# Experts' down weights brought by SyncE's transfers, scatters limited to four in flight, three gathers a sequence

## The diff under test

SyncE's program gets a new function `place_down`, which transfers a job's down weights and bias where ScalarE copied them, and runs it for each routed job behind the row load and the up weights of the job after it. ScalarE's `place_down` and its schedule go. A scatter waits for the landing of the one four before it, on four semaphores. In the retention part GpSimd issues three gathers a sequence and VectorE combines three, over 20 sequences, where it was four over 15.

```diff
+IN_FLIGHT = 4
...
-def down_schedule(jobs):
...
+    def place_down(sp, job):
+
+        for at, s in enumerate(job["sets"]):
+            e = sp.value_load(table[0:1, job["entry"] + at:job["entry"] + at + 1], min_val=1, max_val=NE)
+            if s >= 2:
+                sp.wait_ge(y_taken, users[s - 2][0]["n"] + 1)
+            if s % 2:
+                wait_first_rows(sp, job["layer"])
+            for i, part in enumerate((w_hi, w_lo)):
+                sp.dma_start(w_down[s % 2][:, i, :].bitcast(F32), part[:, ds(e, 1), HID:].squeeze(1).bitcast(F32))\
+                  .then_inc(down_ready[s % 2], 16)
+            sp.dma_start(bias_down[s % 2][:], biases[:, ds(e, 1), CH:CH + 1].squeeze(1)).then_inc(down_ready[s % 2], 16)
+
     def sync_jobs(sp, layer):
-        for job in of_layer[layer]:
-            if job["routed"]:
+        routed = [job for job in of_layer[layer] if job["routed"]]
+        for job, earlier in zip(routed + [None], [None] + routed):
+            if job:
                 load_job(sp, job)
                 place_up(sp, job)
+            if earlier:
+                place_down(sp, earlier)
...
-            if job["routed"]:
-                pe.wait_ge(down_ready, job["sets"][-1] + 1)
+            for s in job["sets"]:
+                pe.wait_ge(down_ready[s % 2], 48 * (s // 2 + 1))
...
-        def place_down(s):
...
-            for i, part in enumerate((w_hi, w_lo)):
-                act.activation(w_down[s % 2][:, i, :], part[:, ds(e, 1), HID:].squeeze(1), ACT.Copy)
-            act.activation(bias_down[s % 2][:], biases[:, ds(e, 1), CH:CH + 1].squeeze(1), ACT.Copy).then_inc(down_ready, 1)
...
         for k in range(BLOCKS):
+            if k >= IN_FLIGHT:
+                pool.wait_ge(scattered[half][k % IN_FLIGHT], 16 * (BLOCKS * layer // IN_FLIGHT + k // IN_FLIGHT))
             pool.indirect_dma_start(m["x_slot_rows"][half], slots_of(half, k), xn[:, half * HALF + k // 2, :], None)\
-                .then_inc(scattered[half], 16)
+                .then_inc(scattered[half][k % IN_FLIGHT], 16)
...
-                for k in spread(gathers(0, 1), 2 * b + p - 1, 0, 2) if p in (1, 2) else ():
-                    ffn["combine"](dve, k)
+                if p in (1, 3, 5):
+                    for k in gathers(0, 1)[3 * b + p // 2:3 * b + p // 2 + 1]:
+                        ffn["combine"](dve, k)
...
-                for k in gathers(0, 1)[4 * (b + 1) + place:4 * (b + 1) + (4 if place == 2 else place + 1)]:
+                for k in gathers(0, 1)[3 * b + 4 + place:3 * b + 5 + place]:
                     ffn["pool_gather"](pool, k)
```

More of the change, by code:

```diff
@@ L112, in ffn_programs @@
     routed_jobs = [job for job in jobs if job["routed"]]
-    users, down_slots = set_users(jobs), down_schedule(jobs)
+    users = set_users(jobs)
     x, w_hi, w_lo, ident = m["x"], m["w_hi"], m["w_lo"], m["ident"][:]
@@ L171, in ffn_programs @@
     m["x_turned"] = x_turned
-    up_ready, down_ready = [sem(f"up_ready{i}") for i in range(UP_SETS)], sem("down_ready")
+    up_ready, down_ready = [sem(f"up_ready{i}") for i in range(UP_SETS)], [sem(f"down_ready{i}") for i in range(2)]
     up_done, gelu_done, hi_done, lo_done = sem("up_done"), sem("gelu_done"), sem("hi_done"), sem("lo_done")
@@ L175, in ffn_programs @@
     rows_done, y_stored, x_updated = sem("rows_done"), m["y_stored"], sem("x_updated")
-    scattered, gathered, combined = [sem(f"scattered{i}") for i in range(2)], m["gathered"], sem("combined")
+    scattered = [[sem(f"scattered{i}_{j}") for j in range(IN_FLIGHT)] for i in range(2)]
+    gathered, combined = m["gathered"], sem("combined")
     STATS = 2 * SUB
@@ L187, in up_weights_at, with wait_scattered, wait_first_rows @@
         return 48 * (s // UP_SETS + 1)
-    def norms_over(layer):
-        return {"scattered": 16 * BLOCKS * (layer + 1), "turned": JOBS * layer + TILES * layer + HALF_TILES}
+    def wait_scattered(engine, layer, half):
+        for landed in scattered[half]:
+            engine.wait_ge(landed, 16 * BLOCKS * (layer + 1) // IN_FLIGHT)
+    def wait_first_rows(engine, layer):
+        wait_scattered(engine, layer, 0)
+        engine.wait_ge(x_turned, JOBS * layer + TILES * layer + HALF_TILES)
     def gathers(layer, half):
@@ L241, in load_job @@
             sp.wait_ge(x_turned, routed_jobs[ordinal - 2]["n"] + 1)
-        sp.wait_ge(scattered[job["half"]], 16 * BLOCKS * (job["layer"] + 1))
+        wait_scattered(sp, job["layer"], job["half"])
         sp.dma_start(xj[ordinal % 2][:], rows_of(m["x_slots"], job)).then_inc(x_loaded[ordinal % 2], 16)
@@ L252, in place_up @@
             if s % UP_SETS == 2:
-                sp.wait_ge(scattered[0], norms_over(job["layer"])["scattered"])
-                sp.wait_ge(x_turned, norms_over(job["layer"])["turned"])
+                wait_first_rows(sp, job["layer"])
             for i, part in enumerate((w_hi, w_lo)):
@@ L496, in hidden @@
                 last.then_inc(gelu_done, 1)
[L497 to L500, removed]
         def take_y(job):
@@ L504, in take_y @@
             act.wait_ge(down_half, 2 * n + 2)
-            if job["routed"]:
-                act.wait_ge(down_ready, job["sets"][-1] + 1)
+            for s in job["sets"]:
+                act.wait_ge(down_ready[s % 2], 48 * (s // 2 + 1))
             if not job["first"]:
@@ L537, in scalar_jobs @@
         take_y(mine[-2])
-        for s in down_slots.get(mine[-1]["n"] + 1, ()):
-            if users[s][0]["layer"] == layer:
-                place_down(s)
         if mine[-2]["routed"]:
```

## What the kernel has to compute

```python
def moe(x):                                   # x: 8192 x 128
    shared = gelu(x @ Wfc_s + bfc_s) @ Wproj_s + bproj_s
    probs = softmax(x @ Wr)
    topk_p, topk_i = top_k(probs, 2)
    gate = scatter(topk_p / topk_p.sum(-1, keepdims=True), topk_i)   # 8192 x 8
    for e in range(8):
        h = gelu(x @ Wfc[e] + bfc[e]) @ Wproj[e] + bproj[e]
        routed = routed + h * gate[:, e:e + 1]
    return shared + routed

def retention(x):                             # 16 heads, key width 8, value width 16
    q, k, v = split_heads(x @ W_qk + b_qk), x @ W_v + b_v
    scores = (q @ k.T) * decay_mask
    scores = scores / clip(abs(scores).sum(-1, keepdims=True), 1.0, 50000.0)
    ret = scores @ v
    ret = ret * rsqrt(mean(ret * ret) + EPS)
    return ((x @ W_g + b_g) * ret) @ W_o + b_o

x = x + 0.5 * moe(layernorm(x))
x = x + retention(layernorm(x))
x = x + 0.5 * moe(layernorm(x))
```

## The kernel as it stood

| | before |
|---|---|
| median of 3 runs | 1512.48 us |
| profiled execution: time, span | 1511.53 us, 1509.7 us |
| busy TensorE, VectorE, ScalarE, GpSimd | 83%, 72%, 67%, 60% |
| routed jobs of layer 0, 300 to 400 us: busy TensorE, ScalarE | 97.37 us, 84.33 us |
| the same stretch: share of the DMA engines, GB/s | 0.61, 188 |
| routed jobs of layer 1, 1300 to 1400 us: busy TensorE, ScalarE | 96.81 us, 83.82 us |
| the same stretch: share of the DMA engines, GB/s | 0.70, 210 |
| retention with gathers, 600 to 700 us: busy TensorE, GpSimd | 84.16 us, 80.65 us |
| retention without, 800 to 900 us: busy TensorE, GpSimd | 91.41 us, 60.67 us |

### One profiled run, no edit

How to read it: one execution, slowest core, us unless ns; L and a number is a source line. 1 busy time by engine, 2 the same in 40 slices (tenths; PEclk the granted TensorE clock), 3 DMA queues, 4 the chain that set the end, 5 groups by cost and what they waited for, 6 DMA issues and landing times.

```text
span 1509.7 us, 31375 instructions
## 1 busy us (share of the span) xinstructions
PE 1254.2 (83%) x10776; PEld 994.3 (66%) x10776; DVE 1087.9 (72%) x2282; ACT 1011.3 (67%) x1837; POOL 910.5 (60%) x716
## 2 busy tenths in 40 slices
PE   5699999999993888878899998669979997999900
PEld 5488777888772566656666666548867876787700
DVE  7778785667884888888888886576658664788732
ACT  1486578888881878777888888127647885888600
POOL 2578157824672588878566555537831874466476
PEclk9999999999996999999999999559989998999955
DMA  9522266656763555545444442001134664577222
GB/s 295 180 86 72 83 192 198 224 168 202 210 192 113 181 167 157 160 157 159 152 158 154 156 157 70 6 13 46 43 131 134 219 205 145 186 209 233 77 79 75
DMA packets 230590, 220.55 MB, mean 146 GB/s; under 512 B 32032, under 2 KB 173856, under 8 KB 230432
## 3 DMA queue, kind: packets, MB, share of 16 engines
q1 hardware_dynamic: 171808, 163.99, 34.0%
q0 software_dynamic: 16384, 33.59, 7.8%
q10 hardware_dynamic: 42240, 20.98, 4.7%
HBM read 81.96 MB, written 85.98 MB: 111 GB/s over the span
## 4 chain that ended last, share of the span: by engine, by line
POOL 22%; PE 19%; issue 13%; DVE 5%; ACT 4%; DMA 2%; ACTq 0%; POOLq 0%; DVEq 0%; SPq 0%
POOL x_slots L859 10%; POOL ret_ssum L1467 5%; POOL ring L871 5%; PE psum L1074 3%; PE psum L1059 2%; PE psum L1040 1%; DMA ring<-y_slots,slot 1%; PE psum L391 1%; PE psum L392 1%; PE psum L393 1%; PE psum L372 1%; ACT ffn_h L495 1%; DVE ret_masked L1345 1%; PE psum L1116 1%; PE psum L374 1%
## 5 line engine op out<-in xcount | busy, mean ns | idle before, releaser
L859 POOL DMA_INDIRECT x_slots<-ffn_xn,slot x256 | 308.5, 1205 | 186.6 <-DVE slot L734 109.8
L871 POOL DMA_INDIRECT ring<-y_slots,slot x256 | 280.8, 1097 | 196.9 <-DMA y_slots<-ffn_y_rows 77.9
L795 DVE TENSOR_TENSOR ffn_h_lo<-ffn_h,ffn_h_hi 128x1024 fp32r<-128x1024 f32 x224 | 274.5, 1225 | 7.8
L495 ACT ACTIVATE ffn_h<-psum,ffn_bias_up 128x512 f32<-128x512 f32 (+1 forms) x384 | 215.1, 613 | 20.4 <-PE psum L374 14.2
L785 DVE TENSOR_TENSOR ffn_x_lo<-psum,ffn_x_hi 128x512 fp32r<-128x512 f32 x112 | 77.3, 690 | 193.1 <-ACT ffn_x_hi L468 193.1
L1467 POOL TENSOR_TENSOR ret_ssum<-ret_ssum,ret_power 128x32 f32<-128x32 f32 x32 | 174.4, 5452 | 35.4 <-DVE ret_ssum L1369 35.2
L1203 ACT ACTIVATE ret_absed<-ret_masked 128x1536 f32<-128x1536 f32 x128 | 189.6, 1481 | 2.1
L1345 DVE TENSOR_TENSOR ret_masked<-psum,ret_mask 128x512 f32<-128x512 f32 x256 | 164.5, 684 | 25.3 <-PE psum L1040 23.1
L793 DVE CAST ffn_h_hi<-ffn_h 128x1024 fp32r<-128x1024 f32 x224 | 155.2, 693 | 3.9 <-PE psum L393 3.6
L1197 ACT ACTIVATE ret_masked<-psum 128x256 f32<-128x256 f32 x256 | 96.1, 384 | 80.7 <-DVE ret_masked L1345 79.9
L777 DVE SCALAR_TENSOR_TENSOR x<-ring,gate,x 128x128 f32<-128x128 f32 x256 | 86.6, 350 | 75.2 <-DMA ring<-y_slots,slot 61.8
(11 more groups left out here) (205 smaller groups left out, 3339.4 us busy)
## 6 DMA issues: line engine op xcount, KB each, us to landing
qk_copies<-ret_parts SPq DMA_DIRECT2D x128, 256.0 KB
ret_qk<-qk_copies SPq DMA_DIRECT2D x32, 1024.0 KB
ffn_xj<-x_slots SPq DMA_DIRECT2D x80, 256.0 KB
y_slots<-ffn_y_rows ACTq DMA_DIRECT2D x80, 256.0 KB
ffn_w_up<-w_hi SPq DMA_DIRECT2D x64, 256.0 KB
ffn_w_up<-w_lo SPq DMA_DIRECT2D x64, 256.0 KB
x_slots<-ffn_y_rows SPq DMA_DIRECT2D x40, 256.0 KB, 3.7
ffn_again_w_up<-w_hi SPq DMA_DIRECT2D x32, 256.0 KB
```

Source lines behind the costliest of these rows:

```text
L495: last = act.activation(to[:, cols], up_ps[c % UP_RING][:, cols], ACT.Gelu_apprx_tanh, bias=added[:, c:c + 1])
L795: dve.tensor_tensor(h_lo[s][:], buf[:], h_hi[s][:].bitcast(F32), ALU.subtract).then_inc(lo_done, 1)
L859: pool.indirect_dma_start(m["x_slot_rows"][half], slots_of(half, k), xn[:, half * HALF + k // 2, :], None)\
L871: pool.indirect_dma_start(ring[:, k % G_RING, :], None, m["y_slot_rows"][half], slots_of(half, k % BLOCKS))\
```

## Measured

Slower: a run takes 7.5% more time than it did.

The kernel takes 1627.23 us (median of 8 runs, 1622.86 to 1633.16) against 1513.06 us before: the ratio is 1.0754, 95% interval 1.0736 to 1.0773. The change costs 114 us.

The account below looks back on a forecast made before the run. It took TensorE, 96 to 97% busy in the expert jobs, to be held up by late row loads, and GpSimd to set the retention path: 1512 + 66 - 7 - 16 - 4, about 1550 us, range 1515 to 1585.

Parts of the forecast that it names:

- The predicted mechanism: Routed jobs: row load queued behind down weights that wait for an output, so TensorE stands still, about twice per pair.
- 66 us of stalls: Routed jobs: TensorE stands still about 2.2 us for late row loads, 30 times in all, 66 us lost.
- 7 us for a scatter wait: Layer 1: some 7 us of the stalls vanish in the wait for the second scatter.
- 4 us for ScalarE: Expert jobs: taking 1.3 us of copies per weight set from ScalarE, which is not the limit, gains perhaps 4 us.
- 16 us for the gathers: Retention part: one GpSimd issue of about 1.25 us less per sequence, fifteen sequences give back about 16 us.
- 1.98 us of room: Routed jobs: time from output taken (1305.61) to TensorE turning loaded rows (1307.59), against 4.2 us for issues and load.
- a limit of four hardly binds: Scatters: four in flight hardly bind, since one lands 2.25 us after its issue.

Follow-up runs that it names:

- the small weights: Against the kernel with three down buffers: down weight transfers cut to 16 of 512 columns from the fourth set of each layer on; 1525.37 us, ratio 1.0121.

## Looking back

### Why the prediction was right in its direction and wrong in its size

The prediction was 1550 us, a loss of 38 us; measured was a loss of 114 us, 1627 us, outside the range of 1515 to 1585.

**The main cause.** The down weights put on SyncE's queue cost about 133 us: with ScalarE's copies put back and the rest of the change left in, the kernel took 1493.07 us. They cost it in two ways, both from SyncE's queue. First, the queue stood before a down weight transfer until an output was taken, 31 times and 106 us in all, with the next row load behind it; with a third buffer, which needs no such wait, the kernel took 1551.41 us, some 74 us less. Second, SyncE's issues and fetches of expert numbers add up to 33.3 us for four routed jobs even without a wait, where TensorE needs 28.1; that accounts for the remaining 58 us, as far as the runs go. With three buffers, leaving out one of the three issues of each down set gave back 29 us of them, cutting 46 MB of weights 22 us.

**The predicted mechanism was right, but it was one of two.** The prediction said that the row load would stand behind a wait for the job just before, at pairs and behind pairs, about 30 times, and that TensorE would stop at the turning. The trace after shows this: 31 waits of SyncE for an output, and 44 waits of TensorE for row loads, 117.5 us, where there were 2 and 17.3 us. Apart from the first wait of layer 1 for its scatters (7.2 us), 31 of the 44 lasted 2.3 to 4.2 us and 12 less than 2. It isn't mainly the traffic: with 47 MB less, 41 such waits and 1603.11 us stay.

**Its size was wrong, step by step.** The prediction added 66 us of stalls and took off 7 us for a scatter wait that would vanish in them, 4 us for ScalarE and 16 us for the gathers. In the profiled executions TensorE's idle time in the feed-forward parts grew by 92 us, its busy time by 45 us for the same work, and the retention part lost 17.6 us. So of the 80 us that were missed, 45 are the clock, which the sum put at nothing, and most of the rest is the stalls, which it made too short. The 7 us did vanish: of the two waits of TensorE for scatters in layer 1, 7.2 and 10.1 us before, the second is gone.

- One stall was put at 2.2 us, from three issues of 0.5 us and a load of 2.73 us: 4.2 us against 1.98 us of room. In the stall shown the rows came 5.29 us after the output was taken, and TensorE waited 3.21 us; the 31 long stalls lasted 3.2 us on average, 100 us together, against 30 of 2.2. The 0.5 us is what an issue lasts; what counts in a sum of several is the distance from start to start, 0.6 to 0.7 us. The load then took 3.19 us from its issue to TensorE's start on its rows.
- The time of SyncE was never added up. A queue that had idle time before got twice the weight transfers. In the kernel before it stood in waits for 75 of 255 us, which is about 8 us in the 28.1 us of four jobs; five more sets of three issues each, 0.65 us apart, are 9.75 us without the fetches (an estimate from these rows), so the second limit could be seen in advance. When the row load was moved ahead of the down weights, the waits for rows nearly vanished, but the kernel still took 1572.34 us: the late transfer was then a weight or a bias, and SyncE still took 33.1 us for four jobs.
- The sum held the clock at full speed. With the stalls the granted clock of the routed jobs fell from 1.00 and 0.97 to 0.90; behind a stall a matmul of 256 columns took 0.41 us instead of 0.28, and in the 4 us from 1403 us on, behind another, the mean grant was 0.62, between the two levels of 1.2 and 2.4 GHz. The same work kept TensorE busy 45 us longer, a third of the 137 us that the feed-forward parts lost. The Trainium skill's page "TensorE: Matmul & The Clock Gate", in Part 1 on the clock gate, says that the throttled clock is the default and that activity releases it. The trace agrees: the matmuls went from 0.41 to 0.28 us within one run of work behind a stall. The share of busy time alone does not tell the clock: with the row load moved ahead, TensorE was granted 0.97 in two stretches with 83 and 84% busy time, where the changed kernel had 0.88 and 0.91 with 84 and 81%.

**ScalarE's 4 us can't be seen.** ScalarE lost 102 us of work in the page's sum, and no gain shows: the kernel with its copies put back, 1493.07 us, is the fastest of all. Every kernel without the copies also carries SyncE's transfers, so no run shows what their removal is worth by itself.

**The gathers were right.** 16 us were predicted; a sequence went from 15.0 to 13.7 us and the retention part from 433.0 to 415.4 us, 17.6 us less. There is some luck in the closeness: fifteen issues of 1.25 us, which the prediction named, are 19 us and not 16. Of the scatters it was said that a limit of four hardly binds. The first scatter of layer 1's first half was issued at 1008.43 us and the last one's transfer began at 1102.32 before, 93.9 us; after, it was 1066.91 to 1160.43, 93.5 us.

**What stays open.** How the last 58 us divide between SyncE's own time, the bytes and the number of DMA packets isn't settled: leaving out the down bias took out packets too, 259102 instead of 272064. The two cuts, 29 and 22 us, were not run together. Both shortened SyncE's round for four jobs, from 33.3 to 30.9 us without the down bias and to 31.4 us with the small weights, which is about 12 us of the kernel's time for 1 us of the round in either case. So the bytes may act through SyncE's round too, and the 5.2 us between 33.3 and 28.1 would then be about 62 us, near the 58 (an estimate from one group of four jobs in each run).

### What to carry to other kernels

Before moving work to a queue that looks free, add up its own time for one round, from the start of an issue to the start of the next and with the fetches of registers, and compare it with the round of the engine that sets the pace. Then look at what stands behind each wait in that queue: a transfer which must wait for a late event delays all that follow, and work that needs no such wait should not be queued behind it. A stall of the matmul engine costs more than its length when the granted clock falls with it; here idle time of 92 us brought 45 us of slower matmuls, while in the kernel with the row load moved ahead about as large a share of idle time, in shorter pieces, left the clock at 0.97.

### What was not expected of the hardware

Where SyncE's program fetches an expert's number, 0.7 to 1.3 us passed between two issues of its queue, up to two and a half times the length of an issue; what part of it the fetch itself takes, the profile doesn't show. The issue of a 2 KB bias transfer takes the queue as long as that of 256 KB: 0.50 against 0.50 to 0.54 us. And TensorE's granted clock was not set by its share of busy time alone: 0.88 and 0.91 in two stretches with 84 and 81%, 0.97 with 83 and 84%.
